# Expert tiles' addresses and first slot loads: three edits to an attention and top-2 expert kernel

**Profile.** The page is one execution under the profiler, slowest core; times in us unless marked ns, Lnnn a source line. Parts: engine busy times, 40 slices in busy tenths (PEclk is TensorE's granted clock), DMA queues, the critical chain, the costliest instruction groups (busy, mean ns, idle before and its releaser), DMA issues.

```text
span 163.1 us, 4994 instructions
## 1 busy us (share of the span) xinstructions
PE 147.1 (90%) x1384; PEld 130.8 (80%) x1384; DVE 110.3 (68%) x447; ACT 113.7 (70%) x335; POOL 117.2 (72%) x190
## 2 busy tenths in 40 slices
PE   5888989998599999778999999999999999999870
PEld 5755736667486768668999999999999999999760
DVE  1799767868785679468988977757645445443593
ACT  3486997998775667439999787788788775676200
POOL 7523877787887878001998998889989888887720
PEclk9999999999999999999999999999999999999996
DMA  4659999968112661265555442100010000100994
GB/s 137 172 182 409 406 407 409 383 105 294 50 49 69 173 153 39 57 135 103 128 123 148 109 102 82 40 1 29 32 54 16 35 31 20 43 30 34 305 341 127
DMA packets 24649, 22.69 MB, mean 139 GB/s; under 512 B 5649, under 2 KB 18331, under 8 KB 24496
## 3 DMA queue, kind: packets, MB, share of 16 engines
q1 hardware_dynamic: 22096, 18.14, 36.9%
q0 software_dynamic: 2528, 4.24, 7.5%
HBM read 16.02 MB, written 7.32 MB: 143 GB/s over the span
## 4 chain that ended last, share of the span: by engine, by line
PE 56%; POOL 25%; issue 7%; DVE 5%; DMA 3%; ACT 0%; SPq 0%; POOLq 0%
PE pOO L1200 27%; POOL slots_dram L471 18%; PE pS L1187 7%; PE pS L1189 6%; PE pS L1188 6%; POOL tick L473 6%; PE pT L1155 3%; PE pS L976 3%; DVE xin L950 2%; DMA slots_dram<-rows,slotrow 2%; DVE xin L946 2%; DMA slots<-slots_dram 1%; PE pS L1027 1%; DVE xin L958 1%; PE pOO L999 1%
## 5 line engine op out<-in xcount | busy, mean ns | idle before, releaser
L610 ACT ACTIVATE xT<-pS,b1t 128x128 f32<-128x128 f32 x188 | 53.9, 376 | 20.0 <-PE pS L1189 20.0
L479 POOL DMA_INDIRECT pairs_dram<-ybuf,pair x47 | 47.7, 1015 | 21.7 <-DVE ybuf L902 12.0
L1200 PE MATMUL pOO<-w,xT 128*128 x376 | 51.7, 281 | 0.0
L1200 PEld LDWEIGHTS pOO<-w,xT 128*128 128x128 f32 x376 | 45.5, 192 | 0.0
L471 POOL DMA_INDIRECT slots_dram<-rows,slotrow x32 | 31.4, 980 | 13.8 <-POOL tick L473 8.9
L1187 PE MATMUL pS<-xT,w1hi 128*128 128x128 f16 x188 | 33.9, 219 | 0.9 <-DVE w L808 0.8
L902 DVE SCALAR_TENSOR_TENSOR ybuf<-pOO,unscale,b2t 128x128 f32<-128x128 f32 x47 | 16.5, 350 | 26.8 <-PE pOO L1200 26.8
L1188 PE MATMUL pS<-xT,w1hi 128*128 128x128 f16 x188 | 33.9, 219 | 0.0
L1189 PE MATMUL pS<-xT,w 128*128 128x128 f16 x188 | 33.9, 219 | 0.0
L1109 PEld LDWEIGHTS pOO<-v,probsT 128*128 128x128 f32 x144 | 17.8, 191 | 8.4 <-issue 4.8
L486 POOL MEMSET tick<- 128x480 f32 x42 | 22.4, 533 | 0.0
(11 more groups left out here) (150 smaller groups left out, 219.2 us busy)
## 6 DMA issues: line engine op xcount, KB each, us to landing
w<-in_L_ffn_W SPq DMA_DIRECT2D x8, 1024.0 KB, 14.8
slots<-slots_dram SPq DMA_DIRECT2D x47, 65.0 KB, 2.0
w<-pairs_dram SPq DMA_DIRECT2D x8, 256.0 KB, 4.0
slots_dram<-slots SPq DMA_DIRECT2D x16, 65.0 KB
xin<-in_L_attn_x SPq DMA_DIRECT2D x4, 256.0 KB, 3.1
b2t<-in_L_ffn_b SPq DMA_DIRECT2D x1, 1024.0 KB, 7.6
out<-xin SPq DMA_DIRECT2D x8, 128.0 KB, 1.9
pairs_dram<-ybuf,pair POOLq DMA_INDIRECT x47
```

What stands on the lines that cost most here:

```text
L479: pool.indirect_dma_start(pairs_dram, bass.IndirectOffsetOnAxis(ap=pair[:, j:j + 1], axis=0), ybuf[:, j % NYB, :], None, bounds_check=NT * ...
L610: ins = nc.scalar.activation(hid[:, j % NHB, here], pA(j)[:, here], ACT.Relu, bias=bias_of[c])
L1200: ins = pe.matmul(pO[r % 2][:, 0:D], hid[:, r % NHB, c * P:(c + 1) * P], second_weights(r, c), start=(c == 0), stop=(c == NCH - 1))
```

**Starting point.**

| | before |
|---|---|
| median of 3 runs | 165.02 us (164.83 to 165.47) |
| the profiled execution's own time | 164.81 us |
| its span, from the first to the last instruction | 163.1 us |
| mean granted TensorE clock | 0.992 of full speed |
| TensorE busy (matmuls) | 147.1 us, 90% |
| VectorE, ScalarE, GpSimd busy | 110.3, 113.7, 117.2 us |

**Computes.**

```python
xn = _layernorm(x, axis=-1)
x = x + attn(xn) + ffn(xn)
...
logits = jnp.einsum('bsd,de->bse', tensor, Wr) + br
probs = jax.nn.softmax(logits, axis=-1)
topv, topi = jax.lax.top_k(probs, NUM_SELECTED)
...
h = jax.nn.relu(jnp.einsum('bsd,edh->bseh', tensor, W1) + b1)
y = jnp.einsum('bseh,ehm->bsem', h, W2) + b2
out = jnp.einsum('bse,bsem->bsm', gate, y)
```

**Change tried.** It does three things.

- `XG` now gives the first four slot loads a semaphore each; tiles 4 to 7 still share one. A second list, `PG`, keeps groups for the pair addresses and for GpSimd's waits, now with tiles 0 to 3 in one group. `pairs_of(0)` waits for the four loads and stands in VectorE's loop at j = 1.
- The addresses of tiles 1 and 2 (with the second weights of tile 0) are computed ahead of slot 0's transposition, not behind tiles 0 and 1. Of the last attention tile, two key tiles now stand between the transpositions of slots 0 and 1 and two behind, for four behind both.
- In the last round of the loop (j = 46) result 44 stands ahead of tile 46's hidden layer.

```diff
-    XG = [0, 2, 4, 8, 12, 24, 36, TILES]
+    XG = [0, 1, 2, 3, 4, 8, 12, 24, 36, TILES]
+
+    PG = [0, 4, 8, 12, 24, 36, TILES]
...
-    FIRST = 4
+    FIRST, SECOND = 4, 6
...
-                if j in XG:
-                    pool.wait_ge(pair_done, XG.index(j) + 1)
+                if j in PG:
+                    pool.wait_ge(pair_done, PG.index(j) + 1)
...
             def pairs_of(n):
-                here = slice(XG[n], XG[n + 1])
-                dve.wait_ge(slots_in[n], 16 * (XG[n + 1] - XG[n]))
+                here = slice(PG[n], PG[n + 1])
+                for m, a in enumerate(XG[:-1]):
+                    if PG[n] <= a < PG[n + 1]:
+                        dve.wait_ge(slots_in[m], 16 * (XG[m + 1] - a))
...
-            pairs_of(0)
             dve.wait_ge(tables_done, 1)
...
-                if j + 1 in XG[1:-1]:
-                    pairs_of(XG.index(j + 1))
+                if j == 1:
+                    pairs_of(0)
+                if j + 1 in PG[1:-1]:
+                    pairs_of(PG.index(j + 1))
...
             weigh(NT - 1, 0, FIRST)
+
+            addresses(1)
+            addresses(2)
             slot_transpose(0)
+            weigh(NT - 1, FIRST, SECOND)
             slot_transpose(1)
-            weigh(NT - 1, FIRST, TB).then_inc(o_done, 1)
+            weigh(NT - 1, SECOND, TB).then_inc(o_done, 1)
             for j in range(TILES):
+                if j == TILES - 1:
+
+                    result(j - 2)
                 hidden(j)
-                if j >= 2:
+                if 2 <= j < TILES - 1:
                     result(j - 2)
                 for i in range(j + AHEAD if j else 2, min(j + AHEAD + 1, TILES)):
                     slot_transpose(i)
-                addresses(j + 1)
+                if j >= 2:
+                    addresses(j + 1)
```

**Outcome.** The kernel now needs 0.63% less time.

The changed kernel takes **164.25 us** (median of 7 runs, 163.77 to 164.93), the kernel before beside it on the same chip 165.47 (7 runs, 164.83 to 165.81): a ratio of 0.9937, 95% interval 0.9908 to 0.9966, or 1.22 us less. Two later repeats gave 0.9922 and 0.9926.

A forecast was written before the change was run, and what follows sets the result against it. TensorE, busy 90% of the span, was taken as the bound, with time to win only at the expert loop's ends. -1.28 + 0.54 = -0.74 us from 164.81 gives 164.1, plus 0.21 for medians: 164.3 us, range 163.5 to 165.2.

The forecast's parts named there:

- the term of the end: End of the expert loop: result 46 starts late behind tile 46's relu, costing 0.54 us.
- The addresses: TensorE before tiles 1 and 2: matmuls wait for register operations, about 1.6 us, which move into the slot wait.
- L808's: Rival at tile 2's start: it waits for VectorE's L808, not for addresses; 165.0 us, chance 0.1.
- the forecast's early end: TensorE's moved address work before slot 0's transposition: ends between 67.7 and 69.7 us, the early one taken.
- The first four counts and the new wait: Start of the loop: slot 0 about 1.1 us sooner, then a wait at slot 4; gain 1.28 us with the addresses.
- the late load is the eighth's: Rival at slot 4's transposition: a stalled eighth load costs its whole delay; gain 0.28, so 165.3 us, chance 0.1.
- The swap: Result 44 ahead of tile 46 at the loop's end: claimed to make result 46 0.54 us late.
- VectorE, which sets the end: End of the kernel: VectorE's additions, without a gap to 160.29, carry the whole 0.54 us delay to the end.
- So no cover: End of the kernel: pair-load waits on TensorE do not hide the swap's delay, so 0.5 to 0.6 us stays.
- the swap can win nothing here: End of the loop: TensorE does the same work without a gap in either order, so no gain.
- the end costs nothing: Rival at the loop's end: result 46 is released sooner than reckoned; -1.28 us, so 163.7 us, chance 0.1.
- The small edits: VectorE's pair addresses of tiles 0 to 3 become one step with four waits, hidden while it waits for result 0: nothing.

The follow-up runs named there:

- x6: Kernel before with tile 2's addresses moved up behind tile 0, next to tile 1's: 165.09 us, ratio 0.9979 to the kernel before.
- x3: Kernel before with only the addresses of tiles 1 and 2 moved ahead of slot 0: 164.39 us, ratio 0.9968 to the kernel before.
- z1: Changed kernel without the swap of result 44 and tile 46, third sitting: 163.93 us, ratio 0.9912 to the kernel before.
- z2: Changed kernel unaltered, repeated in the third sitting: 163.98 us, ratio 0.9926 to the kernel before.
- x1: Changed kernel without the swap of result 44 and tile 46, first sitting: 163.77 us, ratio 0.9931 to the kernel before.
- x7: Changed kernel unaltered, repeated in the second sitting: 164.11 us, ratio 0.9922 to the kernel before.
- x2: Kernel before with only the swap of result 44 and tile 46: 165.10 us, ratio 1.0023 to the kernel before.
- x4: Changed kernel without the swap and with each tile's addresses where they were (counts alone): 164.75 us, ratio 0.9990 to the kernel before.
- z4: Kernel before with only the addresses of tiles 1 and 2 ahead of slot 0, third sitting: 164.20 us, ratio 0.9947 to the kernel before.
- z3: Changed kernel without the swap, a count for each of the first eight loads, third sitting: 163.33 us, ratio 0.9881 to the kernel before.
- x5: Changed kernel without the swap, a count for each of the first eight loads, second sitting: 163.25 us, ratio 0.9878 to the kernel before.

**Why the prediction was right, and where it was not.**

The forecast was 164.3 us; 164.25 was measured, but beside a kernel before that took 165.47 in that sitting. That the times agree to 0.05 us is luck. The gain is the fairer measure: 0.74 us predicted, 1.22, 1.26 and 1.31 measured. The mechanism of the start held, and the term of the end was too large.

**The addresses: right.** The gaps before tiles 1 and 2 were the register operations' and not L808's (x6, x3), and the work now lies in TensorE's wait for the slots, over by 68.4 (the forecast's early end, 67.7, was 0.7 too early). The Trainium skill (Advanced Engine Details and Errata, Sequencer Loop) says that other engine instructions can be read and queued while a control instruction's microcode runs. This kernel does not agree: in x6 eleven such operations ahead of tile 1 kept its matmuls back until 0.2 us after the last, though tile 1 needs only its own addresses.

**The first four counts and the new wait: right in kind and nearly in size.** Without the swap, 1.28 us were predicted, and 1.10 and 1.36 measured. Tiles 0 and 1 were forecast near 70.4 and 71.3; they started at 70.63 and 71.60 in the change and at 70.20 and 71.20 in z1. The wait before slot 4 was to end by 72.9; it did in z1, z2 and x1 (72.77, 72.60, 72.78) and not in the other two traces of the change: 73.34 in x7 and 73.71 in the first, where the eighth load was issued 0.7 us late and landed 2.4 us after. There the rival *the late load is the eighth's* shows its face: in that one execution tile 2 started as late as in the profile before. As the usual case it is refuted by the comparisons above, since the change was faster in all three sittings that had it.

Addresses alone gave 0.48 and 1.09 us, counts alone 0.12, which its interval can't tell from nothing, and both 1.10 and 1.36. Up to tile 2 the four counts add nothing to the addresses: in x3 and x1 the first slot load is issued at 66.36 and tile 2 starts at 72.91 and 72.94, in both after the wait for slots 4 to 7. What both win over the addresses alone in x1 (0.62 us) and z1 (0.27) must come later; x3's trace has it in VectorE's waits for pair loads (8.42 against 6.82), and whether the counts shorten these is not shown.

**The swap: mis-sized.** The working, up to VectorE's last take, was 0.54 us and the traces show 0.55. Result 46 starts 0.51 us later than it would straight behind result 45 (152.56 for 151.16 + 0.89 = 152.05); the row shows only 0.29 us of idle TensorE, for 0.5 forecast, because the row of result 45 runs until 152.27.

The step that failed is "VectorE, which sets the end", and with it "So no cover". In the profile before, GpSimd set the end, 0.4 us behind SyncE, and the swap lets GpSimd end sooner, so "the swap can win nothing here" was right for TensorE and wrong for GpSimd. On the whole time the swap cost 0.1 us in the traces, with 0.23 (x2) and 0.05 (z2 over z1) between the medians. So the rival *the end costs nothing* is nearly right, but for another reason than its own: result 46 was not released sooner than reckoned. With 0.1 for 0.54 the forecast's own sum is -1.18 us, beside 1.22 to 1.31 measured.

**The small edits: right.** VectorE's later step for tiles 0 to 3 shows up nowhere in the 79.32 us.

**What to carry to other kernels.**

Where a matmul starts late behind a sequencer's register work, believe the end of that work over the releaser that the profile names; moving the work to another place shows which is right. A count shared by several loads is only as early as the last of them, so, when the first tiles are made to start sooner, divide the counts as far as the new order reaches: here eight counts gave another 0.6 us over four. And before calling a delay at the end uncovered, read when each engine's own work ends, and not only the one with the last visible instruction: here GpSimd, whose last scatter starts before 156 us, was through later than the output.

**What was not expected of the hardware.**

The issue of the second slot load took 0.90 to 1.27 us in nine of the thirteen traces, and some 0.37 at most in the other four (before, x4, z1, z4). It did so in kernels with the old counts (x2: 0.97, x3: 1.04, x6: 0.90) as with the new (x1: 1.06, x7: 1.27, z2: 1.04), so the change did not bring it. The profile before happened to be without it, and the prediction knew of no such thing. It moves the later slot loads back only in part: in seven of the nine the first load had been issued sooner (66.35 to 66.51 us, for 66.83 to 67.67 in the four), and the third is issued at 68.00 to 68.19, for 67.92 to 68.76. In the change's first trace and x7 it had not (66.86 and 66.82); there the third load follows at 68.66 and 68.83, and tile 2 starts latest of all traces with early addresses. What stalls the issue was not tried.

The pair loads were a second surprise. The first of the eight is issued between 148.4 (z3) and 150.2 us (x4), and their median time to land is 3.9 to 5.3 us, longest in x5, one of the two kernels whose loop ends first. In x3 the first is issued at 149.6, later than in x1 (148.9), though the outputs come equally early. SyncE waits there for a scatter of GpSimd's to land: the one that starts at 146.61 in x3 and at 146.65 in x1, with the first pair load 2.96 and 2.23 us behind it. Why it takes longer in x3 is open. With eight counts this is the next bound: VectorE waits about 0.9 (z3) and 1.4 us (x5) for these loads, and the execution ends 91.41 and 91.93 us after tile 2's start, for 90.85 in z1.
